# First FFN product by Strassen's seven block products, in groups of 256 rows

### Which function is being tuned?

```python
x = x + attn(layernorm(x), Wqkv, bqkv, Wo, bo)
x = x + matmul(fake_quant(layernorm(x)), fake_quant(ctx_4096))
xf = x.reshape(1024, 1024)
inter = xf @ c1_w.T @ c2_w.T                         # rank 16, 3584 columns
blk = inter.reshape(1024, 56, 64)
idx = argmax(blk, axis=-1) + arange(0, 3584, 64)
h = relu(einsum('bkm,bm->bk', w1[idx], xf))
x = x + einsum('bk,bkm->bm', h, w2t[idx])
```

### Which lines change?

The 3584 hidden rows are taken in 14 groups of 256. Such a group of w1 is a 2 x 2 array of blocks (128 hidden rows x 512 input columns: r11, r12, r21, r22), and x transposed is one of 2 x 2 blocks (512 input columns x 512 tokens). Its product has eight block products of 12 matmuls. The first three groups (`plain_hidden`) compute it so; the other eleven (`fast_hidden`) compute it with seven block products in Strassen's way (Winograd's form). The four sums of w1 blocks are made on GpSimd in each fast group (`combine`), the four sums of x blocks T1 to T4 once, on GpSimd, during the plain groups; eight block sums of the products are made on VectorE in each fast group (`make_u2` to `make_c21`), with a copy of the first product by ScalarE. The low parts of w2 and of T1 to T4 overwrite their raw values. The mask is no longer transposed, copied and multiplied in: a pick that is *not* taken is 1, and a matmul of it with a diagonal of -2^120 adds a huge negative number to the tile in PSUM (`hidden_mask`), before ReLU is taken with the high part (`hi_h`) and with the low part (`lo_h`). The scores of two token tiles fill one bank (two matmuls of 256 columns), and the picks are worked out there, in float32 in PSUM.

```diff
+PLAIN = 3
+FIRST_ORDER = [(0, 0), (1, 0), (0, 1), (1, 1)]
+PLAIN_ORDER = [(0, 1), (1, 1), (0, 0), (1, 0)]
+FAST_ORDER = [(0, 0), (0, 1), (1, 1), (1, 0)]
+C_BANK = {(0, 0): 4, (0, 1): 2, (1, 1): 1, (1, 0): 0}
+FIRST_BANKS = [3, 5, 4, 0, 2, 1, 3, 5, 4, 0, 2, 1, 3, 5, 4, 0]
+UNIT_BANKS = [5, 3, 4, 1, 2, 0, 5, 3, 4, 1, 2, 0, 5, 3, 4, 1]
+SUMS = ("u2", "u4", "c11", "u7", "v22", "c12", "c22", "c21")
...
+    T_hi = {n: at(f"T{n}_hi", 96 + 16 * i, [P, H, SB], F32R) for i, n in enumerate((1, 2, 4))}
+    T_lo = {n: at(f"T{n}_lo", 104 + 16 * i, [P, H, SB], F32R) for i, n in enumerate((1, 2, 4))}
...
+            def load_r(g, i):
+                r, a = divmod(i, 2)
+                sp.dma_start(raws[i][:, :, :].rearrange("p k m -> p (k m)"),
+                             w1[g * GJ + r][:, a * BANK:(a + 1) * BANK]).then_inc(r_loaded[i], 16)
+            def load_w2(g, j):
+                sp.dma_start(w2_raw[:, j, :], w2[g * GJ + j]).then_inc(w2_loaded[j], 16)
...
+            def next_group(g, last):
+                sp.wait_ge(hid_done, g * 4 + 4)
+                for i in (2, 3, 0, 1):
+                    load_r(g + 1, i)
                 if not last:
-                    sp.wait_ge(c2_done, g + 1)
-                    load_c2(g + 1)
-                for i in range(NW - 2 if last else NW):
-                    sp.wait_ge(w_lo_done, g * NW + (i + 1))
-                    which, j = WSEQ[(i + 2) % NW]
-                    load_w(which, j, g + 1 if i + 2 >= NW else g, i % 2)
-
-            with sp.Fori(0, NG - 1) as g:
-                group(g, False)
-            group(NG - 1, True)
-            for t in range(NT - 1):
-                sp.wait_ge(bank_free, unit_nth(NG - 1, 2 * t + 1) + 1)
+                    sp.wait_ge(c2_done, g + 2)
+                    load_c2(g + 2)
+                sp.wait_ge(unit_done, g * NU + NU)
+                for j in range(GJ):
+                    load_w2(g + 1, j)
...
+            def lo_A(g, i, raw, hi, lo):
+                pool.wait_ge(A_hi_done, cuts_before(g) + (i + 1))
+                nc.gpsimd.tensor_tensor(lo[:, :, :], raw[:, :, :], hi[:, :, :].bitcast(F32), ALU.subtract).then_inc(A_lo_done, 1)
...
+            def T_step(dst, a, b, op, half):
+                k = slice(2 * half, 2 * half + 2)
+                a, b = (v[:, k, :].bitcast(F32) for v in (a, b))
+                nc.gpsimd.tensor_tensor(dst[:, k, :], a, b, op).then_inc(T_summing, 1)
+                steps[0] += 1
+                pool.wait_ge(T_summing, steps[0])
+            def sum_T1(half):
+                T_step(T_raw[1], B12[0], B11[0], ALU.subtract, half)
+                T_step(T_raw[1], T_raw[1], B12[1], ALU.add, half)
+                T_step(T_raw[1], T_raw[1], B11[1], ALU.subtract, half)
+            def sum_T2(half):
+                T_step(T_raw[2], B22[0], T_raw[1], ALU.subtract, half)
+                T_step(T_raw[2], T_raw[2], B22[1], ALU.add, half)
+            def sum_T4(half):
+                T_step(T_raw[4], B21[0], T_raw[2], ALU.subtract, half)
+                T_step(T_raw[4], T_raw[4], B21[1], ALU.add, half)
+            def sum_T3(half):
+                T_step(T3_part, B22[0], B12[0], ALU.subtract, half)
+                T_step(T3_part, T3_part, B22[1], ALU.add, half)
+                T_step(T_raw[3], T3_part, B12[1], ALU.subtract, half)
...
+            pool.wait_ge(u1_done, 1)
+            sum_T1(0)
+            sum_T1(1)
+            for i in range(4):
+                plain_lo(1, i)
+            sum_T2(0)
+            sum_T2(1)
+            lo_w2(1, 0)
+            lo_w2(1, 1)
+            sum_T4(0)
+            sum_T4(1)
+            lo_T(1, 0)
+            lo_T(1, 1)
+            for i in range(4):
+                plain_lo(2, i)
+            lo_T(2, 0)
+            lo_T(2, 1)
+            lo_T(4, 0)
+            lo_T(4, 1)
+            lo_w2(2, 0)
+            lo_w2(2, 1)
+            pool.wait_ge(hid_done, 4 * 2 + 2)
+            sum_T3(0)
+            sum_T3(1)
+            lo_T(3, 0)
+            lo_T(3, 1)
+            def combine(g, n, dst, a, b, op):
+                nc.gpsimd.tensor_tensor(dst[:, :, :], a[:, :, :], b[:, :, :], op).then_inc(comb_done, 1)
+                pool.wait_ge(comb_done, fast(g, 4, n))
+            with pool.Fori(PLAIN, NG) as g:
+                pool.wait_ge(r_loaded[2], g * 16 + 16)
+                pool.wait_ge(r_loaded[3], g * 16 + 16)
+                combine(g, 0, tmp, r21, r22, ALU.add)
+                lo_A(g, 0, r11, slot0, lo_A11)
+                lo_A(g, 1, tmp, slot1, lo_S1)
+                combine(g, 1, tmp, tmp, r11, ALU.subtract)
+                combine(g, 2, r21, r11, r21, ALU.subtract)
+                pool.wait_ge(r_loaded[1], g * 16 + 16)
+                combine(g, 3, r11, r12, tmp, ALU.subtract)
+                lo_A(g, 2, tmp, slot2, cut_tmp)
+                lo_A(g, 3, r12, slot0, lo_r12)
+                lo_A(g, 4, r21, slot1, lo_r21)
+                lo_w2(g, 0)
+                lo_A(g, 5, r11, slot2, lo_r11)
+                lo_w2(g, 1)
+                lo_A(g, 6, r22, slot0, lo_r22)
...
+            with act.Fori(PLAIN, NG) as g:
+                act.wait_ge(hid_done, g * 4)
+                act.wait_ge(r_loaded[0], g * 16 + 16)
+                hi_A(g, 0, r11, slot0)
+                act.wait_ge(comb_done, fast(g, 4, 0))
+                hi_A(g, 1, tmp, slot1)
+                act.wait_ge(comb_done, fast(g, 4, 1))
+                hi_A(g, 2, tmp, slot2)
+                copy_p1(g)
+                act.wait_ge(r_loaded[1], g * 16 + 16)
+                hi_A(g, 3, r12, slot0)
+                act.wait_ge(prod_done, fast(g, 4, 1))
+                act.wait_ge(comb_done, fast(g, 4, 2))
+                hi_A(g, 4, r21, slot1)
+                hi_w2(g, 0)
+                act.wait_ge(prod_done, fast(g, 4, 2))
+                act.wait_ge(comb_done, fast(g, 4, 3))
+                hi_A(g, 5, r11, slot2)
+                hi_w2(g, 1)
+                hi_h(g, 0, 0)
+                act.wait_ge(r_loaded[3], g * 16 + 16)
+                hi_A(g, 6, r22, slot0)
+                for c in FAST_ORDER[1:]:
+                    hi_h(g, *c)
...
+            def pick_first(g, i, off=0):
+                sc = score_bank[i % 2][:, :].rearrange("p (b w) -> p b w", w=BLK)
+                pk = pick[:, 2 * i:2 * i + 2, :].rearrange("p t (b w) -> p (t b) w", w=BLK)
+                wide = [P, BANK // BLK, BLK]
+                od = order[:, :].rearrange("p (o w) -> p o w", o=1).to_broadcast(wide)
+                top = bmax[:, :].rearrange("p (b o) -> p b o", o=1).to_broadcast(wide)
+                first = cmax[:, :].rearrange("p (b o) -> p b o", o=1).to_broadcast(wide)
+                dve.wait_ge(score_done, g * PAIRS + (i + 1))
+                link(nc.vector.tensor_tensor(sc, sc, top, ALU.is_equal), off)
+                link(nc.vector.tensor_tensor(sc, sc, od, ALU.mult), off)
+                link(nc.vector.tensor_reduce(cmax[:, :], sc, AX.X, ALU.max), off)
+                nc.vector.tensor_tensor(pk, sc, first, ALU.not_equal).then_inc(pick_ready, 1)
...
+            def lo_h(g, r, b):
+                dve.wait_ge(h_hi_done, g * 4 + (c_order(g).index((r, b)) + 1))
+                s = slice(b * SB, (b + 1) * SB)
+                nc.vector.scalar_tensor_tensor(h_lo[:, r, s], bank[C_BANK[r, b]][:, :], 0.0,
+                                               h_hi[:, r, s].bitcast(F32), ALU.max, ALU.subtract).then_inc(h_lo_done, 1)
+            def add_sum(dst, src, part):
+                return nc.vector.tensor_tensor(dst, bank[src][:, :], part, ALU.add).then_inc(sum_done, 1)
+            def make_u2(g):
+                dve.wait_ge(p1_copied, fast(g, 1, 0))
+                dve.wait_ge(prod_done, fast(g, 4, 2))
+                add_sum(u2, 1, p1)
+                dve.wait_ge(sum_done, summed(g, "u2"))
+            def make_u4(g):
+                add_sum(u4, 2, u2)
+            def make_c11(g):
+                dve.wait_ge(hid_done, g * 4 + 1)
+                add_sum(bank[4][:, :], 4, p1)
+            def make_u7(g):
+                dve.wait_ge(prod_done, fast(g, 4, 3))
+                add_sum(u7, 3, u2)
+            def make_v22(g):
+                dve.wait_ge(sum_done, summed(g, "u7"))
+                add_sum(v22, 3, u4)
+            def make_c12(g):
+                dve.wait_ge(hid_done, g * 4 + 2)
+                add_sum(bank[2][:, :], 2, u4)
+            def make_c22(g):
+                dve.wait_ge(hid_done, g * 4 + 3)
+                dve.wait_ge(sum_done, summed(g, "c12"))
+                add_sum(bank[1][:, :], 1, v22)
+            def make_c21(g):
+                dve.wait_ge(hid_done, g * 4 + 4)
+                add_sum(bank[0][:, :], 0, u7)
...
+            def unit_sums(g, off=0):
+                pick_first(g + 1, 0, off)
+                for p in range(4):
+                    add_unit(g, p)
+                pick_first(g + 1, 1, off)
+                for p in range(4, NU):
+                    add_unit(g, p)
```

(273 more changed lines are left out.)

426 lines of the change are left out of this document (140 added, 286 removed).

### What did one profiled run look like?

The page is one execution under the profiler, slowest core; times in us unless marked ns, Lnnn a source line. Parts: engine busy times, 40 slices in busy tenths (PEclk is TensorE's granted clock), DMA queues, the critical chain, the costliest instruction groups (busy, mean ns, idle before and its releaser), DMA issues.

```text
span 848.2 us, 10814 instructions
## 1 busy us (share of the span) xinstructions
PE 819.0 (97%) x3928; PEld 660.3 (78%) x3932; DVE 514.4 (61%) x812; ACT 232.4 (27%) x324; POOL 251.3 (30%) x120
## 2 busy tenths in 40 slices
PE   4999998989899999999999999999999999999998
PEld 4988976457688888878887888888888888778886
DVE  4555799999957842676248823784268624882222
ACT  5456526673320231021201231013202220123100
POOL 2844488515510242013401241024202340134100
PEclk9999999999999999999999999999999999999999
DMA  8126401001310112002200031012200230012022
GB/s 339 40 96 202 149 1 53 10 5 63 100 50 12 51 57 93 12 25 74 99 12 25 25 99 49 12 49 74 74 12 25 74 99 0 25 29 94 0 100 99
DMA packets 16791, 53.20 MB, mean 63 GB/s; under 512 B 3200, under 2 KB 3456, under 8 KB 16640
## 3 DMA queue, kind: packets, MB, share of 16 engines
q1 hardware_dynamic: 16624, 51.85, 18.0%
q10 hardware_dynamic: 144, 1.05, 0.4%
HBM read 48.70 MB, written 4.19 MB: 62 GB/s over the span
## 4 chain that ended last, share of the span: by engine, by line
PE 86%; DVE 11%; ACT 1%; DMA 1%; issue 1%; POOL 0%; SPq 0%; ACTq 0%; DVEq 0%
PE bank L1191 15%; PE bank L1192 15%; PE bank L1193 15%; PE bank L1372 12%; PE bank L1373 12%; PE bank L1374 12%; DVE stats L798 2%; PE bank L1348 1%; PE bank L1337 1%; DVE x L914 1%; DVE xT_lo L827 1%; DVE xn L893 1%; DMA W_raw<-wqkv 1%; DVE pick L964 1%; DVE pairs L1055 1%
## 5 line engine op out<-in xcount | busy, mean ns | idle before, releaser
L472 POOL TENSOR_TENSOR w_lo<-w_raw,w_hi 128x1024 fp32r<-128x1024 f32 x56 | 141.0, 2531 | 471.3 <-ACT w_hi L601 471.3
L1372 PE MATMUL bank<-w_hi,h_hi 128*128 128x512 f32 x448 | 177.6, 396 | 0.0
L1191 PE MATMUL bank<-xT_hi,w_hi 128*128 128x512 f32 x448 | 176.5, 394 | 0.0
L1192 PE MATMUL bank<-xT_lo,w_hi 128*128 128x512 f32 x448 | 175.1, 391 | 0.0
L1193 PE MATMUL bank<-xT_hi,w_lo 128*128 128x512 f32 x448 | 175.0, 391 | 0.0
L1374 PE MATMUL bank<-w_hi,h_lo 128*128 128x512 f32 x448 | 174.7, 390 | 0.0
L1373 PE MATMUL bank<-w_lo,h_hi 128*128 128x512 f32 x448 | 174.6, 390 | 0.0
L972 DVE SCALAR_TENSOR_TENSOR bank<-bank,maskT 128x512 f32<-128x512 f32 x56 | 38.9, 698 | 155.1 <-PE bank L1193 153.4
L987 DVE TENSOR_TENSOR x<-bank,x 128x512 f32<-128x512 f32 x112 | 76.8, 688 | 76.6 <-PE bank L1374 75.2
L608 ACT ACTIVATE maskT<-bank 128x512 bf16<-128x512 bf16 x56 | 33.5, 597 | 291.3 <-PE bank L1348 291.3
L1193 PEld LDWEIGHTS bank<-xT_hi,w_lo 128*128 128x128 f32 x448 | 84.5, 189 | 17.7
(11 more groups left out here) (142 smaller groups left out, 962.7 us busy)
## 6 DMA issues: line engine op xcount, KB each, us to landing
w_raw<-w SPq DMA_DIRECT2D x56, 512.0 KB, 3.3
x<-x_in SPq DMA_DIRECT2D x8, 512.0 KB, 10.5
ctx_raw<-ctx_in SPq DMA_DIRECT2D x8, 512.0 KB, 3.7
xn<-ctx_in SPq DMA_DIRECT2D x8, 512.0 KB, 5.2
out<-x SPq DMA_DIRECT2D x7, 512.0 KB, 2.6
W_raw<-wqkv SPq DMA_DIRECT2D x6, 512.0 KB, 10.1
c_raw<-c SPq DMA_DIRECT2D x56, 32.0 KB, 1.8
Wo_raw<-wo ACTq DMA_DIRECT2D x1, 1024.0 KB, 4.7
```

What stands on the lines that cost most here:

```text
L472: nc.gpsimd.tensor_tensor(lo, raw, hi.bitcast(F32), ALU.subtract).then_inc(w_lo_done, 1)
L1191: nc.tensor.matmul(dst, ah, bh, start=n == 0, stop=False)
L1192: nc.tensor.matmul(dst, ah, bl, start=False, stop=False)
L1372: nc.tensor.matmul(dst, h_hi[:, j, m], w2_hi[:, j, c], start=j == 0, stop=False)
```

### How fast was the old version?

| | us |
|---|---|
| median of 3 runs | 847.22 (846.91 to 848.11) |
| profiled execution, its own time | 849.98 |
| its span | 848.2 |
| TensorE matmul busy | 819.0 (97%) |
| VectorE busy | 514.4 (61%) |
| GpSimd busy | 251.3 (30%) |
| ScalarE busy | 232.4 (27%) |
| granted TensorE clock, mean of the span | 0.996 of full speed |

### What was expected?

The prediction took TensorE's number of matmuls to set the time, other engines only keeping up. From 847.2 us it took off 30.2 for fewer matmuls and added 6 for waits: 823 us, range 818 to 836.

### What happened to the run time?

Change in run time: -2.7%.

The changed kernel takes 824.98 us (823.73 to 826.08), the kernel before 847.66 us in the same comparison: the ratio is 0.9728, with a 95% interval of 0.971 to 0.9745, or 23 us less.

What follows compares the result with a forecast made beforehand.

Steps and rivals of the forecast that it cites:

- Fewer matmuls save 30.2 us: TensorE, 11 fast groups of 14: seven block products of 12 matmuls instead of eight, 0.229 us each, 30.2 us off the path.
- Score and pick work on TensorE stays as it was: TensorE: score matmuls half as wide and twice as many, mask adds replacing as many transposes; no change in time.
- 0.3 us lost in each fast group, 3 us in all: End of a hidden part: last block sums and cuts, 3.0 us, behind only 3.3 us of product and masks.
- 36.5 of 43.5: VectorE in a fast group of about 43.5 us: sums, picks, low parts and c2 cut take 36.5 us, 84%.
- 1.5 us in each of two plain groups for the fourth pick, 3 us: Two plain groups after the first: mask follows the first tile at once, fourth pick ends about 1.5 us later; 3 us.
- The block sums of the inputs end before the first fast group: GpSimd: 20 block sums of the inputs at 2.5 us should end before the first fast group.
- The other side: Fast groups: VectorE, in strict order beside busier GpSimd, can't keep up; 47 us per group, 862 us; slower given 0.08.

### Why was the prediction right, and which of its terms were not?

The main cause of the outcome is the number of matmuls. In the kernel before, from its second group on, the chain was TensorE alone, and in the changed kernel 11 of 14 groups have 84 instead of 96 matmuls of 512 columns in their first product. With those 12 matmuls put back, and nothing else, the kernel took 855.40 us instead of 824.98 us. That is 30.4 us, or 29.5 us by the ratios to the kernel before, for 132 matmuls: 0.22 to 0.23 us each, the distance between two of them in the trace.

Point by point, with what the prediction put first:

- *Fewer matmuls save 30.2 us.* Right: 29.5 to 30.4 us measured. (The sum took 0.229 us for a matmul; three distances of 0.70 us together, the reading that it named, would have given 30.8 us.)
- *Score and pick work on TensorE stays as it was, and the rest of the change costs nothing.* The first half is right: a pair of 256-column score matmuls has 0.23 us in the chain, like one of 512 columns before, and four masks 0.24 us, like four transposes before. The second was not said but was in the sum. With eight block products in every group, the tiles in an order that waits for no pick, and the rest of the change kept, the kernel took 851.11 us, 2.4 us more than before. So the rest has no gain of its own, and a small cost that the sum left out.
- *0.3 us lost in each fast group, 3 us in all, because the last block sums and cuts only just fit.* Wrong in size: TensorE waits nowhere in the fast groups. It was close: in one of them the last low part that the first unit needs (the second of a pair that begins at 408.54 and lasts 1.43 us) ends at 409.97 us, and TensorE begins the units at 410.42 us, behind the last masks. VectorE also had less to do than was reckoned, 33.8 us of 43.06 instead of 36.5 of 43.5, mostly since output sums in a row stand 0.62 us apart (four in 2.47 us) and not 0.75.
- *1.5 us in each of two plain groups for the fourth pick, 3 us.* The mechanism was right and the term too small: 2.4 us each, 4.8 in all. Before group 2 the last output sum ends at 299.5 us, 0.9 us behind TensorE's last unit, and the two picks after it end at 306.55 us; the first tile takes TensorE only from 298.63 to 304.1 us. With the order of group 1 changed so that the tiles that need the fourth pick come third and fourth, its wait went and no other came; the kernel took 824.04 us.
- *The block sums of the inputs end before the first fast group.* Right: no wait of TensorE for them.
- *Not foreseen: the first tile.* It now goes to bank 4, which the very last transposes of x hold until their low parts are cut. TensorE waits 4.1 us for that bank, and afterwards 12 matmuls run 0.43 us apart instead of 0.23, at 1.2 GHz, another 2.4 us (granted clock 0.84 and 0.82 in the stretches 190 to 198 and 198 to 210 us). With that tile in bank 0 the wait fell to 0.8 us and the kernel took 821.94 us, 3.0 us less.

That the sum came out only 2 us low is in part luck: an unneeded term of 3 us stood against 1.8 us too little for the picks and 2.4 us for the rest of the change. The 6.5 us at the first tile show only in part in the difference, since the kernel before had 3.5 us of waits for picks and scores in its own first group and eight matmuls at the lower clock (granted 0.79 in the stretch 228 to 236 us). By the runs the account is: 29.5 to 30.4 us for the matmuls, less 2.4 us for the rest of the change, its start with it, less 4.8 us for the waits of the plain groups, 22.3 to 23.2 us; 22.7 us was measured.

*The other side was that VectorE could not keep up beside a busier GpSimd.* It did not come true, and one part of the change is why. With the picks worked out in SBUF as before, and all else as changed, the kernel took 842.97 us, so 17 to 18 of 23 us were lost. Without Strassen's sums on GpSimd, the picks in PSUM and the rest together had gained nothing; with them, the picks in PSUM carry most of the gain. But the loss came in the three plain groups, where GpSimd makes the sums of the inputs, and not in the fast groups, where the prediction looked for it: TensorE waited 16.3 us there for picks and output sums instead of 4.8 us, and ran at a mean granted clock of 0.95 instead of 1.00.

### What carries over to other kernels?

Where one engine is the whole chain, count its instructions and multiply by their distance in the trace; then ask of every other engine not how busy it is, but what stands in its queue in front of the one result that the chain waits for. An algorithm that trades the bound engine's work for sums on others can lose most of its gain where those sums slow each other, here 17 to 18 of 23 us: keep one large operand of VectorE in PSUM while GpSimd is busy. When the order of banks changes, look up who held the first bank last.

### What did the runs show of the hardware?

In these traces an operation of VectorE with two inputs in SBUF was held until the operation of GpSimd under way had ended, and one that reads PSUM was not. With the picks in SBUF, one that takes 0.42 us undisturbed began at 258.11 us, beside a cut of GpSimd begun at 257.92, and lasted 2.43 us. In the changed kernel itself the difference of c2 (64 x 256 elements, both inputs in SBUF) shows it:

```profile
L1105 DVE TENSOR_TENSOR c_stack<-c_raw,c_stack x14: 422/1394/2580, 194.1 to 744.9; 64x256 fp32r<-64x256 f32 x14
```

```profile
L1121 DVE TENSOR_TENSOR pick<-bank,cmax x56: 691/691/692, 205.8 to 784.9; 128x512 bf16<-128x512 f32 x56
```

(duration in ns, least, median, most). The first is 0.42 to 2.58 us for the same work, the second 0.69 us every time; with the picks in SBUF the same step took 0.69 to 2.05 us, and the multiplication before it 0.42 to 2.55 us. The Trainium skill, "SBUF — State Buffer", section "Who interferes with whom", says that a VectorE instruction with two SBUF inputs contends with a GpSimd instruction that reads SBUF, and that tensor_reduce never contends on this chip; its section "Summary: rules for kernel authors" says that the second one to issue blocks fully until the first finishes. The traces agree, the reduction of the picks from SBUF at 0.69 us included, and GpSimd is held in its turn: beside the operation that ends at 263.29 us, a sum of the inputs begun at 262.71 lasted 2.82 us instead of some 2.4. That it can also be an operation with one input in SBUF is shown by the copy that casts c2: 0.29 to 2.36 us for the same work. The first of the two sections counts copies and casts among those that can contend, where their operands meet its conditions.

Of the lower clock: it came after waits of TensorE of 2.4 to 4.1 us, but not after each of them, and in the kernel before it came after two waits of 1.2 and 0.9 us between 225.8 and 228.3 us. In the changed kernel it followed the wait of 4.1 us and neither of the two of 2.4 us; with the first tile in bank 0 it followed the first wait of 2.4 us, and with the order of group 1 changed it followed the only one. So removing a wait gave back 3.9 and 1.8 us by the ratios, 3.0 and 0.9 us by the medians, where wait and clock together promised 5.7 and 2.4. Two matmuls of 256 columns took 0.23 us of the chain together, no more than one of 512.
